# Three fixed slots for each expert: another order of tiles and weight loads in a mixture-of-experts kernel on eight cores

**Profiler page.** One profiled execution on the slowest core, in us unless ns is written; L12 is line 12 of the kernel. 1 busy time (PEld: TensorE's weight loads), 2 busy tenths in 40 slices (PEclk: granted clock), 3 DMA queues, 4 the chain that ended last, 5 costly groups with the idle time before them and its releaser, 6 DMA issues.

```text
span 2473.4 us, 30164 instructions; the slowest of 8 cores (2398.2 to 2473.4 us)
## 1 busy us (share of the span) xinstructions
PE 1721.7 (70%) x9667; PEld 844.3 (34%) x9667; DVE 868.3 (35%) x1517; ACT 561.3 (23%) x904; POOL 793.5 (32%) x829
## 2 busy tenths in 40 slices
PE   2879677677868879842475788876768969798500
PEld 1434333233434434421222344333334524354200
DVE  5565212112212212226557666211212212232356
ACT  5101012112212212225624300111212212222100
POOL 0001334344545546410000101234445646465100
PEclk9999878888989989975685799988889989899855
DMA  8985689999799998758796899589899798895398
GB/s 226 134 144 95 110 177 204 189 210 182 156 188 191 205 201 156 185 146 304 221 126 115 109 123 163 122 200 198 207 230 201 199 183 218 214 249 182 125 323 302
DMA packets 133543, 458.37 MB, mean 185 GB/s; under 512 B 61953, under 2 KB 62081, under 8 KB 114962
## 3 DMA queue, kind: packets, MB, share of 16 engines
q0 software_dynamic: 103376, 349.49, 72.2%
q1 hardware_dynamic: 27842, 98.57, 11.5%
q10 hardware_dynamic: 2176, 8.39, 1.1%
HBM read 1322.91 MB, written 157.29 MB: 598 GB/s over the span
## 4 chain that ended last, share of the span: by engine, by line
DMA 37%; PE 37%; DVE 10%; issue 8%; POOL 3%; another core or an unknown queue 2%; ACT 2%; ACTq 0%; DVEq 0%; SPq 0%; POOLq 0%
DMA wT<-wch,idxwi 18%; PE pa L369 8%; PE pb L353 7%; PE pa L380 6%; DMA xfm<-wch,idxwi 5%; DMA x_sb<-wch,idxwi 5%; PE pb L305 4%; DMA x_sb<-xs_d 4%; DMA wT<-pout_d 3%; DVE x_sb L889 3%; PE pa L287 3%; PE pa L275 2%; PE pb L330 2%; DMA xln_d<-xln 2%
## 5 line engine op out<-in xcount | busy, mean ns | idle before, releaser
L862 DVE COPY hfm<-pb 128x512 bf16<-128x512 bf16 x190 | 80.7, 425 | 948.8 <-PE pb L339 948.8
L369 PE MATMUL pa<-wT,xgT 128*128 128x512 bf16 x912 | 256.0, 431 | 206.5 <-DMA wT<-wch,idxwi 206.4
L1024 ACT ACTIVATE sG<-pa 128x512 bf16<-128x512 f32 x190 | 113.5, 597 | 627.3 <-PE pa L369 627.3
L353 PE MATMUL pb<-wT,hfm 128*128 128x512 bf16 x912 | 217.6, 382 | 18.7 <-DMA wT<-wch,idxwi 18.7
L380 PE MATMUL pa<-wT,xgT 128*128 128x512 bf16 x912 | 218.8, 383 | 0.0
L1108 POOL DMA_INDIRECT xln<-xln_d,rowi x76 | 78.2, 1029 | 423.3 <-issue 156.4
L1122 POOL DMA_INDIRECT wT<-wch,idxwi x171 | 170.3, 996 | 134.0 <-issue 48.7
L369 PEld LDWEIGHTS pa<-wT,xgT 128*128 128x128 bf16 x912 | 94.5, 106 | 346.0 <-issue 264.1
L889 DVE SCALAR_TENSOR_TENSOR x_sb<-wT,w4a,x_sb 128x1024 f32<-128x1024 f32 x128 | 164.4, 1285 | 124.4 <-DMA x_sb<-xs_d 79.9
L877 DVE TENSOR_TENSOR sG<-pa,sG 128x512 bf16<-128x512 f32 x190 | 131.5, 692 | 216.3 <-PE pa L380 216.3
L1108 POOL DMA_INDIRECT hfm<-xln_d,rowi x76 | 78.1, 1027 | 326.5 <-PE pb L330 207.4
(11 more groups left out here) (217 smaller groups left out, 2438.5 us busy)
## 6 DMA issues: line engine op xcount, KB each, us to landing
wT<-pout_d SPq DMA_DIRECT2D x32, 2048.0 KB, 9.9
wcache<-wch POOLq DMA_DIRECT2D x32, 1024.0 KB, 80.0
x_sb<-x ACTq DMA_DIRECT2D x8, 1024.0 KB, 17.9
wT<-wsh POOLq DMA_DIRECT2D x4, 2048.0 KB, 17.9
y<-x_sb SPq DMA_DIRECT2D x16, 512.0 KB, 11.3
xs_d<-x_sb SPq DMA_DIRECT2D x14, 512.0 KB, 46.5
x_sb<-xs_d SPq DMA_DIRECT2D x14, 512.0 KB, 12.7
xln_d<-xln SPq DMA_DIRECT2D x22, 256.0 KB, 2.7
```

Source lines behind the costliest of these rows:

```text
L353: i_ = te.matmul(pD[h2][:, 0:512], hT[k % 2][:, 128 * c:128 * (c + 1)], wL[b][:, o:o + 512], start=(c == 0), stop=(c == IC - 1))
L369: i_ = te.matmul(pGU[k % 2][:, 0:512], xT[:, 128 * kk:128 * (kk + 1)], wL[b][:, 512 * kk:512 * (kk + 1)], start=(kk == 0), stop=(kk == KC ...
```

**Starting point.**

| | us |
|---|---|
| median of 3 runs (2486.09 to 2504.12) | 2501.68 |
| profiled execution: span of its slowest core, core 5 | 2473.4 |
| spans of the eight cores in it | 2398.2 to 2473.4 |
| first sparse stage of core 5, from 276 to 1077 | 801 |
| attention and the rest between the stages | 514 |
| second sparse stage, from 1591 to 2322 | 731 |

**Reference program.**

```python
def _L0_ffn_ref(hidden_states, ...):         # E = 32, TOP_K = 4, I = 512, H = 1024
    topk_idx, topk_w = _route(tokens, ...)   # 4 of 32 experts, out of 2 of 4 groups
    gate_vals = silu(einsum('th,eih->tei', tokens, gate_w))
    up_vals = einsum('th,eih->tei', tokens, up_w)
    expert_out = einsum('tei,ehi->teh', gate_vals * up_vals, down_w)
    mixed = sum over the token's 4 experts of topk_w * expert_out
    return mixed + shared expert(hidden_states)

x = x + 0.5 * _L0_ffn_ref(_layernorm(x), ...)
x = x + _L0_attn_ref(_layernorm(x), wq, wk, wv, wo)     # one head, causal
x = x + 0.5 * _L0_ffn_ref(_layernorm(x), ...)
```

**Patch.** There are now 96 slots, three for each expert whatever its number of tiles. A tile beyond an expert's third gets a virtual slot number (`VIRT` upwards) and goes to a slot that another expert leaves free: `dve_place_offsets` makes the numbers of free slots (`vid`), `dve_onehot` compares with these numbers, and `dve_slots` gives `idxwi` the overflowing expert where there is one, else an index out of bounds. The order of the steps is a constant (`ORDER`): expert g's slots stand at 3g, 3g + 5 and 3g + 10, sorted. Expert g uses buffer g % 5 through its three slots. Its weights are loaded by direct DMAs with addresses fixed in the program (`pool_sp_gu`, `pool_sp_dn`), once its buffer's last expert is through its third slot. Ahead of the second and of the third slot an indirect DMA (`pool_sp_over`) loads all three weight matrices of an overflowing expert into the same buffer, or moves nothing; the gate group of these slots waits for it. Gate/up and down weights lie in one tensor `wall`, with rows of 48 KB, and `wcache` is filled from its slices. The first experts' loads are placed anew: expert 2 ahead of the wait for the token lists, expert 1 after the last shared up part, experts 3 and 4 after the first steps. The buffers are assigned in another order, and constants and semaphore counts follow.

In the diff "..." also stands for removed lines that the listing above shows.

```diff
@@ -26,13 +26,18 @@
 KC = H // 128
 IC = I // 128
 NSUB = NTW // 128
-NSCHED = (4 * T + 32 * 127) // 128
+NG = NR
+NSCHED = 3 * NG
 NL = 5
-PL = NSCHED // NL
+SPREAD = 5
+ORDER = [(g, i) for _, g, i in sorted((3 * g + SPREAD * i, g, i)
+                                      for g in range(NG) for i in range(3))]
+GN = [len(range(b, NG, NL)) for b in range(NL)]
+VIRT = 128
 XB = 5
 MX = 5
 NX = 7
-WCOL = ((0, 8192), (8192, 12288))
+KN = [len(range(q, NSCHED, MX)) for q in range(MX)]
 
 SEM_NAMES = (
     "s_x0", "s_x1", "s_x2", "s_x3", "s_x4", "s_x5", "s_x6", "s_x7", "s_bias", "s_w", "s_rw", "s_pool", "s_pe", "s_dve", "dv",
...
     x_b = x_sb[:, :].bitcast(BF16)
-    wL = [x_b[:, 0:12288], wT_sb[1][:, 0:12288], wT_sb[0][:, 0:12288],
-          wT_sb[2][:, 0:12288], xfm[:, 0:12288]]
+    wL = [wT_sb[1][:, 0:12288], xfm[:, 0:12288], x_b[:, 0:12288],
+          wT_sb[0][:, 0:12288], wT_sb[2][:, 0:12288]]
     mgb = [wT_sb[b][:, 0:8192].bitcast(F32) for b in (0, 2)]
     xg2 = sb("xg2", [128, 1024], BF16)
...
@@ -342,9 +351,11 @@
 
     def pe_sp_down(te, inv, k):
         J = NSCHED * inv + k
-        b = k % NL
+        g, i = ORDER[k]
+        b = g % NL
         te.wait_ge(S["sp_ht"], J + 1)
-        te.wait_ge(S[f"sp_wd{b}"], 16 * (PL * inv + k // NL + 1))
+        if i == 0:
+            te.wait_ge(S[f"sp_wd{b}"], 16 * (GN[b] * inv + g // NL + 1))
         for h2 in range(2):
             if 2 * J + h2 >= 2:
                 te.wait_ge(S["sp_ev"], 2 * J + h2 - 1)
@@ -358,11 +369,15 @@
         pe_sp_xtr(te, inv, 0)
         for k in range(NSCHED):
             J = NSCHED * inv + k
-            b = k % NL
-            n_ = 16 * (PL * inv + k // NL + 1)
+            g, i = ORDER[k]
+            b = g % NL
+            m = GN[b] * inv + g // NL
             xT = xgT[:, 1024 * (k % 2):1024 * (k % 2 + 1)]
             te.wait_ge(S["sp_xt"], J + 1)
-            te.wait_ge(S[f"sp_wg{b}"], n_)
+            if i == 0:
+                te.wait_ge(S[f"sp_wg{b}"], 16 * (m + 1))
+            else:
+                te.wait_ge(S[f"sp_wo{b}"], 16 * (2 * m + i))
             if k >= 2:
                 te.wait_ge(S["sp_act"], J - 1)
             for kk in range(KC):
@@ -659,50 +674,59 @@
         v.wait_ge(dv.sem, k)
         k = dv(v.tensor_copy(out=ntf[:, :], in_=nti[:, :]))
         v.wait_ge(dv.sem, k)
...
+        k = dv(v.tensor_scalar(out=ntf[:, :], in0=ntf[:, :], scalar1=1.0, scalar2=None,
+                               op0=ALU.max))
+        v.wait_ge(dv.sem, k)
+        sc = [scan[n][:, :].rearrange("p (r c) -> p r c", r=2) for n in range(2)]
+        free_ei = free3.rearrange("p (e i) -> p e i", i=3)
+        vid_ei = vidf.rearrange("p (e i) -> p e i", i=3)
+        k = dv(v.tensor_tensor(
+            out=free_ei, in0=ntf[:, :].unsqueeze(2).broadcast_to([128, 32, 3]),
+            in1=iota3[:, :].unsqueeze(1).broadcast_to([128, 32, 3]), op=ALU.is_le))
+        dv(v.tensor_scalar(out=sc[0][:, 0, 16:48], in0=ntf[:, :], scalar1=-3.0, scalar2=0.0,
+                           op0=ALU.add, op1=ALU.max))
+        v.wait_ge(dv.sem, k)
+        k = dv(v.tensor_reduce(out=sc[0][:, 1, 16:48], in_=free_ei, axis=AX.X, op=ALU.add))
+        v.wait_ge(dv.sem, k)
+        k = dv(v.tensor_scalar(out=ntf[:, :], in0=ntf[:, :], scalar1=-3.0, scalar2=0.0,
+                               op0=ALU.add, op1=ALU.max))
+        dv(v.tensor_copy(out=ovjump, in_=sc[0][:, 1, 16:48]))
         for n, sh in enumerate((1, 2, 4, 8, 16)):
...
+            v.wait_ge(dv.sem, dv.n)
+            src, dst = sc[n % 2], sc[(n + 1) % 2]
+            k = dv(v.tensor_tensor(out=dst[:, :, 16:48], in0=src[:, :, 16:48],
+                                   in1=src[:, :, 16 - sh:48 - sh], op=ALU.add))
+        v.wait_ge(dv.sem, k)
+        dv(v.tensor_copy(out=ovend[:, :], in_=sc[1][:, 0, 16:48]))
+        k = dv(v.tensor_tensor(out=vid_ei[:, :, 1], in0=sc[1][:, 1, 16:48], in1=ovjump,
                                op=ALU.subtract))
...
+        dv(v.memset(vid_ei[:, :, 0], 0.0))
+        v.wait_ge(dv.sem, k)
+        k = dv(v.tensor_tensor(out=vid_ei[:, :, 2], in0=vid_ei[:, :, 1],
+                               in1=free_ei[:, :, 1], op=ALU.add))
+        dv(v.tensor_tensor(out=ovjump, in0=ovend[:, :], in1=ntf[:, :], op=ALU.subtract))
+        v.wait_ge(dv.sem, dv.n)
+        k = dv(v.scalar_tensor_tensor(out=vidf, in0=vidf, scalar=float(VIRT),
+                                      in1=iota_j[:, :], op0=ALU.add, op1=ALU.subtract))
+        dv(v.tensor_scalar(out=ovjump, in0=ovjump, scalar1=128.0,
+                           scalar2=128.0 * VIRT - 384.0, op0=ALU.mult, op1=ALU.add))
+        v.wait_ge(dv.sem, k)
+        k = dv(v.tensor_tensor(out=vidf, in0=vidf, in1=free3, op=ALU.mult))
+        v.wait_ge(dv.sem, k)
+        dv(v.tensor_tensor(out=ovjump, in0=ovjump, in1=e384[:, :], op=ALU.subtract))
+        k = dv(v.tensor_tensor(out=vidf, in0=vidf, in1=iota_j[:, :], op=ALU.add))
+        v.wait_ge(dv.sem, k)
+        dv(v.tensor_copy(out=vid[:, :], in_=vidf))
+        rank3 = pX[:, 0:512].rearrange("p (t e) -> p t e", e=32)
+        dv(v.scalar_tensor_tensor(
+            out=rt1.rearrange("p (t e) -> p t e", e=32), in0=rank3, scalar=384.0,
+            in1=ovjump.unsqueeze(1).broadcast_to([128, TT, 32]),
+            op0=ALU.is_ge, op1=ALU.mult))
         k = dv(v.tensor_tensor(
...
+            out=rt0.rearrange("p (t e) -> p t e", e=32), in0=rank3,
+            in1=e384[:, :].unsqueeze(1).broadcast_to([128, TT, 32]), op=ALU.add))
+        v.wait_ge(dv.sem, k)
+        k = dv(v.tensor_tensor(out=rt0, in0=rt0, in1=rt1, op=ALU.add))
 
     def dve_place_tokens(v, dv):
         v.wait_ge(dv.sem, dv.n)
@@ -755,25 +779,23 @@
 
     def dve_slots(v, dv, inv):
         v.wait_ge(S["rt_ab"], TT * (inv + 1))
+        k = dv(v.tensor_scalar(out=ovskip, in0=vidf, scalar1=-float(VIRT), scalar2=None,
+                               op0=ALU.add))
+        v.wait_ge(dv.sem, k)
         k = dv(v.tensor_tensor(
             out=cmp_j.rearrange("p (j e) -> p j e", e=32),
...
+            in0=ovend[:, :].unsqueeze(1).broadcast_to([128, NSCHED, 32]),
+            in1=ovskip.unsqueeze(2).broadcast_to([128, NSCHED, 32]), op=ALU.is_le))
+        v.wait_ge(dv.sem, k)
+        k = dv(v.tensor_reduce(out=ovexp, in_=cmp_j.rearrange("p (j e) -> p j e", e=32),
                                axis=AX.X, op=ALU.add))
...
+        v.wait_ge(dv.sem, k)
+        dv(v.tensor_scalar(out=ovexp, in0=ovexp, scalar1=128.0, scalar2=jcol[:, 0:1],
+                           op0=ALU.mult, op1=ALU.add))
+        k = dv(v.tensor_scalar(out=ovskip, in0=free3, scalar1=-65536.0, scalar2=65536.0,
                                op0=ALU.mult, op1=ALU.add))
         v.wait_ge(dv.sem, k)
...
+        dv(v.tensor_tensor(out=idxwi[:, :], in0=ovskip, in1=ovexp, op=ALU.add))
         v.wait_ge(S["rt_r"], TT * (inv + 1))
         k = dv(v.tensor_scalar(out=rzero[:, :], in0=pR[:, NSCHED:2 * NSCHED], scalar1=0.0,
                                scalar2=100000.0, op0=ALU.is_equal, op1=ALU.mult))
@@ -1102,7 +1126,7 @@
 
     def pool_sp_x(g, inv, k, bound):
         b = k % XB
-        j = PL * (k % NL) + k // NL
+        j = 3 * ORDER[k][0] + ORDER[k][1]
         if k >= XB:
             g.wait_ge(S["sp_tr"], NSCHED * inv + k - XB + 1)
         g.indirect_dma_start(
@@ -1113,20 +1137,27 @@
     def pool_convert(g, lo, hi):
         for e in range(lo, hi):
             g.dma_start(out=wcache[128 * e:128 * (e + 1), :],
-                        in_=wch[1][128 * e:128 * (e + 1), :]).then_inc(S["w_cv"], 16)
-
-    def pool_sp_w(g, inv, k, bound, part):
-        b = k % NL
-        j = PL * b + k // NL
-        src = wcache if inv == 1 and part == 1 else wch[part]
+                        in_=wall[128 * e:128 * (e + 1), 8192:12288]).then_inc(S["w_cv"], 16)
+
+    def pool_sp_gu(g, e):
+        g.dma_start(out=wL[e % NL][:, 0:8192],
+                    in_=wall[128 * e:128 * (e + 1), 0:8192]).then_inc(S[f"sp_wg{e % NL}"], 16)
+
+    def pool_sp_dn(g, inv, e):
+        src = (wcache[128 * e:128 * (e + 1), :] if inv == 1
+               else wall[128 * e:128 * (e + 1), 8192:12288])
+        g.dma_start(out=wL[e % NL][:, 8192:12288], in_=src).then_inc(S[f"sp_wd{e % NL}"], 16)
+
+    def pool_sp_over(g, e, i, bound):
+        j = 3 * e + i
         g.indirect_dma_start(
-            out=wL[b][:, WCOL[part][0]:WCOL[part][1]], out_offset=None, in_=src,
+            out=wL[e % NL], out_offset=None, in_=wall,
             in_offset=IndirectOffsetOnAxis(idxwi[:, j:j + 1], 0),
             bounds_check=bound["wc"],
-            oob_is_err=False).then_inc(S[f"sp_w{'gd'[part]}{b}"], 16)
+            oob_is_err=False).then_inc(S[f"sp_wo{e % NL}"], 16)
 
     def pool_sp_out(g, inv, k, bound):
-        j = PL * (k % NL) + k // NL
+        j = 3 * ORDER[k][0] + ORDER[k][1]
         g.wait_ge(S["sp_ev"], 2 * (NSCHED * inv + k + 1))
         g.indirect_dma_start(
             out=pout_d, out_offset=IndirectOffsetOnAxis(srow[:, j:j + 1], 0),
```

(78 more changed lines are left out.)

61 lines of the change are left out of this document (23 added, 38 removed).

**Effect.** Run time went down by 4.4%.

The changed kernel takes 2390.44 us (median of 4 runs, 2387.43 to 2395.78); the kernel before takes 2502.9 on the same chip. The ratio is 0.9564, with a 95% interval of 0.9524 to 0.9603: 4.4% faster. The forecast was 2366 in a range of 2310 to 2455.

The account below looks back on a forecast made before the run. DMA was taken as the bound, idling between bursts of expert loads and at stage ends. From 2473.4 us, 52 and 78 off the two stages and 6 off routing gave 2337, plus 28.3 made 2366 us, range 2310 to 2455.

Parts of the forecast that it names:

- Bound and fill: Sparse stages: DMA is the bound all through, its queue doesn't run dry, share 0.97 or more between the ends.
- rival (1): Sparse stages: spread loads are faster (4.3 us a MB seen), PE becomes the bound; 2275 at best, halfway 2320; 13%.
- rival (2): Sparse stages: queue isn't kept full, skips and late issues leave DMA at 0.90 and 0.84; 2469; 13%.
- The clock: PE in the sparse stages: each stall costs its slow gate group, 3.57 us against 1.89; the up group is back at 1.89.
- rival (3): Sparse stages: a stall before every third step could hold PE at 1.2 GHz; 2650; 5%.
- The price of a load: Expert weight loads: 18.9 us an expert in the first pass, 15.3 in the second, kept unchanged for the new order.
- the sum's own parts: Sparse stages: start, 29 loads, traffic, seven-step tail and last down part; 749 us first, 653 second with 5 added.
- rival (4): Expert loads and wcache copies dearer, by slices or all cores streaming at once; ten per cent, 2475, no change; 8%.
- 358 GB/s a core: Skill's rate for two cores streaming from one HBM domain; first-pass load 17.6 us, that stage 38 us shorter.
- Routing: `place_offsets` on DVE, outside the stages: 8.4 us against 11.2, 3 us less a pass.
- The 28.3 us laid on top: Whole kernel: the runs' median, 2501.68, stands 28.3 us above the profiled span; added to the 2337 sum.
- within some 20 us: Spans of the cores: alike within some 20 us, as their bound doesn't depend on how experts fall.

Follow-up runs that it names:

- e1_burst: Changed kernel with only the step order altered: five experts start one after another, then take second, then third slots; 2619.7 us, ratio 1.0574 to the kernel before.
- e3_two_tensors: Changed kernel with expert loads and wcache copies reading whole rows of two tensors, not slices of `wall`; 2393.9 us, ratio 0.9648 to the kernel before.
- e4_indirect: As e3_two_tensors, but expert loads are again indirect DMAs, with constant indices; 2391.8 us, ratio 0.9641 to the kernel before.
- e7_consecutive: Changed kernel without overflow DMAs and their waits, experts 3 and 4 loaded early, each expert's three slots consecutive; 2370.2 us, ratio 0.9558 to the kernel before.

**Why the prediction came out as it did.**

**Bound and fill: borne out in the main.** DMA is at 0.99 from 14 us after the start until 41 or 44 before the end, skips are the visible waits, one every third step, and the longest is 10.6: as written. In the second stage the waits on skips sum to 86.8 us in 29, longest 7.7, where I wrote 0 to 3 each. At the end one more wait of 3.2 us for the last skip, at 1034.44, came after the last stall, where I wrote seven steps without one. `e1_burst` shows that the gain is lost where demand comes in bursts. Rival (1) falls with the waits on DMA, rival (2) with the 0.99.

**The clock: borne out.** A stall costs its gate group (3.57 us at 503.72) and the up group behind it is at 1.89, as in the earlier trace rows; behind the stall at 528.71 the up group takes 2.44, so at times a part of it is slow too. The granted clock is 0.90 and 0.95, and rival (3) falls. The Trainium skill (TensorE: Matmul & The Clock Gate, section HAM oscillation — how this bites in real kernels) has the clock drop at waits for DMA; here it does, for one group and at times a part of the next.

**The price of a load: the step that failed.** By the sum's own parts the first stage should be 14 + 696 + 39 = 749 and is 14 + 716 + 41; the second 14 + 597 + 42 = 653 and is 14 + 620 + 44. Start and end are right within 2 us; the middle is 20 and 23 too long. Work is 0.94 x 771 = 725 and 0.92 x 678 = 624 us; less 148 of traffic, by 29 loads, that is 19.9 and 16.4 us a load, where I took 18.9 and 15.3. (The excess over 29 loads, 29 and 32 us, is partly hidden in the ends, whose 13 us of work the sum left in the middle; 1% of idle time gives 7 back.) The step at fault reads "Ten per cent dearer would be +55 and +44. I take my price": loads are 5 and 7% dearer, halfway to rival (4).

What makes it dear? Not slices (`e3_two_tensors`), not the form (`e4_indirect`). `e1_burst` has the same loads, and its core 1 works 0.78 x 889 = 693 us: (693 - 148)/29 = 18.8 us, the price before. The price follows how steadily the queues are fed. The mean 16 KB packet of the first stage goes the same way: 1482 to 1599 ns on the eight cores of `e1_burst`, 1564 to 1619 before, 1649 to 1678 in the changed kernel.

The trace of the kernel before, read on all cores, shows one cause: whether the neighbour loads too (cores 0 and 1, 2 and 3, 4 and 5, 6 and 7). The prediction took its 15.3 us from core 5 between 1600 and 1640, at 204 GB/s and 0.99, with core 4 at 0.91. In the same 40 us core 6 moved 263 GB/s at a full share, with core 7 at 0.41 (first core 6, then core 7):

```profile
1600.00:1640.00 40.00, 26.62 (x126) 12.75 (x128) 6.49 (x11) 5.91 (x10) 18.09 (x18) 0.79 1.01 263
```

```profile
1600.00:1640.00 40.00, 40.00 (x240) 20.30 (x239) 11.84 (x20) 11.78 (x20) 27.08 (x27) 1.00 0.41 127
```

Cut the stages (300 to 1000 and 1620 to 2160) into pieces of 10 us and keep those with a core's own share at 0.98 or more. Where the neighbour is below 0.7, the 16 KB packets take 1285 ns in the first stage and 1268 in the second (13 and 11 pieces); where it is at 0.98 or more, 1649 and 1648 (124 and 83). Sorted by any other core, the two means differ by 9% once and else by at most some 4. The spans of two neighbours are laid on each other from their starts here; shifted by 20 us, the relation is gone. So a full queue of one's own does not make a load dear, and the 4.3 us a MB of rival (1) were read at 2050 to 2100 with core 4 at 0.70. In the changed kernel both are nearly always full, and the discount is gone: what rival (4) called "all cores streaming at once", of which the neighbour's part is shown. That is about half of the rise: over all pieces with a full share packets go from 1579 and 1567 ns to 1672 and 1674, and with both neighbours full still from 1649 and 1648 to 1696 and 1706. Where the other half comes from stays open.

The Trainium skill's 358 GB/s a core (DMA: Bandwidth & Descriptors, section Bandwidth) was not reached: 6.29 MB in 19.9 us is 316.

**Outside the stages.** Routing is borne out by its sum: on the mean of the cores the first stage starts 3 us earlier (at 270.8 instead of 273.6). PE waits in two parts of 3.75 and 1.57 us instead of the 6.82 of the earlier trace rows, only 1.5 us less, but the group behind the wait is at 1.89 now, where it took 3.57:

```profile
130.10 1.89 PE L296 MATMUL pa<-xfm,wT 128*128 128x512 bf16 x8 [3.75 <-DVE hfm L866]
...
135.29 1.89 PE L296 MATMUL pa<-xfm,wT 128*128 128x512 bf16 x8 [1.57 <-DVE hfm L866]
```

The rest is 2394.2 - 771 - 678 = 945 us, where 935 was forecast; cores range over 921 to 947 there, and I didn't pursue it. The copies to `wcache` hold nothing up: PE's first gate waits for no weight.

**The 28.3 us laid on top: wrong, and lucky.** The profiled span came out at 2394 against 2337, 57 us over (22 and 25 in the stages, 10 outside). But the profiled run took 2395.78, only 1.6 above its slowest core. What I added as lying around the program must have been mostly the difference between executions of the kernel before. Of the 57 us it hid 27, and the median of the runs lies 5 below the profiled run: some 24 are left, the miss that the total shows. By its working alone, without this luck, the forecast would have been some 50 us too low. Cores "within some 20 us" was wrong as well: they are 39 apart (75 before), though their stages agree within 8 and 17.

**What to carry to other kernels.**

Where one queue that serves in order is the bound, work out its load in each period and spread the demand evenly; what bursts leave idle between them is not made up. Whatever is issued behind a large transfer lands with it, an empty transfer or a small gather too, so the order of issue needs the same care as the order of use, and more prefetch only moves the wait (`e7_consecutive`). A price taken where the neighbour core rests part of the time is too low for a kernel that keeps both full: look at the neighbour's share in the same stretch before taking it. Here 5 to 7% would have been the margin.

**What the hardware showed unexpectedly.**

With its own DMA engines full, a core's 16 KB packet took 1285 ns while its neighbour was below 0.7 of full DMA, and 1649 while both were full; no other core had such an effect. The same transfer took 18.8 us of DMA time in a stage at a share of 0.78 and 19.9 in one at 0.94, from f32 in memory to bf16. For an indirect transfer that moves no byte PE waited 35.48 us, as it stood behind two loads. And one step less between a load and its skip cost 57 us, most of it in the second pass, where a stretch fell from 1.01 to 0.91 of full DMA.
